# Attention in an adaLN block: row maxima over two PSUM banks at a time, and scores by single heads

### What is the reference?

```python
B, T, C = 2, 2048, 256          # H = 16 heads, hd = 16
h = _layernorm(x) * (1 + ca) + sa
qkv = h @ w_attn + b_attn       # -> q, k, v: B, H, T, hd
att = einsum('bhqd,bhkd->bhqk', q, k) * hd ** (-0.5)
att = where(causal, att, -inf)
y = softmax(att) @ v
x = x + ga * (y @ w_proj + b_proj)
...
x = x + gb * ffn(layernorm(x) * (1 + cb) + sb)
```

### What does the change do?

A unit of maxima now covers up to two banks: two heads of 512 or 384 keys, or all four heads of 256 or 128 keys. VectorE reduces it in one operation. The ring has two places of two banks (banks 3 to 6; three places in the ramp) instead of three of one bank. The scores are formed head by head into a ring of three banks (0 to 2), one head in each of the four slots of a step, and ScalarE takes one exponential for each head. The bank for the product with the values moves from 6 to 7. The values of the step before stay in slots 2 and 3.

```diff
@@ units and counts
             _keys = GT if _j < _qb else (_t + 1) * P
-            _n = GT // _keys
+            _n = min(QUAD, 2 * (GT // _keys))
             UNITS += [(_qb, _t, (_h, _n), _j, _keys, _j == _qb) for _h in range(0, QUAD, _n)]
-NS, NU, NP = len(STEPS), len(UNITS), 2 * len(STEPS)
+NS, NU, NE = len(STEPS), len(UNITS), QUAD * len(STEPS)
 SLOTS = 4
-MOD_AT = [30, 38, 46, 54]
+MOD_AT = [14, 18, 22, 26]
...
-            order.insert(last + TURN_AFTER, ("max", (1, qb)))
+            order.insert(last + TURN_AFTER // 2, ("max", (1, qb)))
...
-        sT = banks[:, 0:4, :]
-
-        RING = {False: [4, 5, 7], True: [4, 5, 7, 0, 1, 2, 3]}
-        o_ps = banks[:, 6, :]
+        SCORES = 3
+
+        RING = {False: [3, 5], True: [3, 5, 0]}
+        o_ps = banks[:, 7, :]
@@ max_unit
+                per = GT // keys
                 for i in range(nh):
-                    at = i * keys
+                    into, at = bank + i // per, i % per * keys
                     for c in STRIPS:
-                        mm = pe.matmul(banks[c:c + STRIP, bank, at:at + keys], ...
+                        mm = pe.matmul(banks[c:c + STRIP, into, at:at + keys], ...
@@ scores
-            def scores(s, p):
+            def scores(s, h):
                 qb, kt = STEPS[s]
-                lo = max(0, kt * P - qb * GT)
-                if kt == 0 and p == 0:
+                lo, e = max(0, kt * P - qb * GT), NE * G + QUAD * s + h
+                if kt == 0 and h == 0:
                     pe.wait_ge(rows_in[qb], 16 * (G + 1))
-                need(pe, exp_ok, NP * G + 2 * s + p - 1)
-                for h in (2 * p, 2 * p + 1):
-                    for c in STRIPS:
-                        mm = pe.matmul(sT[c:c + STRIP, h, lo:GT], k_in[...], q_in[...], start=True, stop=True,
-                                       tile_position=(0, c))
+                need(pe, exp_ok, e + 1 - SCORES)
+                for c in STRIPS:
+                    mm = pe.matmul(banks[c:c + STRIP, e % SCORES, lo:GT], k_in[...], q_in[...], start=True, stop=True,
+                                   tile_position=(0, c))
                 mm.then_inc(sT_mm, 1)
@@ tensor_part
                     if kind != "ramp":
-                        if k < 2:
-                            scores(s, k)
-                        elif s or kind != "first":
+                        scores(s, k)
+                        if k >= 2 and (s or kind != "first"):
                             values(pe, G, buf, s - 1, k - 2)
@@ vector_part
-                        dve.reduce_max(part_max[:, qb % 2, h0:h0 + nh, t, j:j + 1],
-                                       banks[:, bank, 0:nh * keys].rearrange("p (h k) -> p h k", h=nh),
-                                       AX.X).then_inc(ring_read, 1)
+                        per = GT // keys
+                        if per == 1:
+                            scored = banks[:, bank:bank + nh, 0:keys]
+                        else:
+                            scored = banks[:, bank:bank + nh // per, :].rearrange("p a (h k) -> p (a h) k", h=per)
+                        dve.reduce_max(part_max[:, qb % 2, h0:h0 + nh, t, j:j + 1], scored, AX.X).then_inc(ring_read, 1)
@@ scalar_part
-                for p in range(2):
-                    act.wait_ge(sT_mm, NP * G + 2 * s + p + 1)
-                    act.activation(probs[:, s % 2, 2 * p:2 * p + 2, lo:GT], sT[:, 2 * p:2 * p + 2, lo:GT], ACT.Exp)\
-                       .then_inc(exp_ok, 1)
+                for h in range(QUAD):
+                    e = NE * G + QUAD * s + h
+                    act.wait_ge(sT_mm, e + 1)
+                    act.activation(probs[:, s % 2, h, lo:GT], banks[:, e % SCORES, lo:GT], ACT.Exp).then_inc(exp_ok, 1)
```

More of the change, by code:

```diff
@@ L696, in sync_part @@
                         wait_apart(sp, qk_in[j], 16 * len(PIECES) * (G + 1), passed)
-                    wait_apart(sp, sT_mm, NP * G + 2 * s, passed)
+                    wait_apart(sp, sT_mm, NE * G + QUAD * s, passed)
                     load_pieces(sp, kept, qs_dram, ks_dram, G + 1, (place + 1) % BUFS, j, pieces)
@@ L700, in sync_part @@
                     sp.wait_ge(mod_mm, 2 * B)
-                    sp.wait_ge(sT_mm, NP * G + 2 * s)
+                    sp.wait_ge(sT_mm, NE * G + QUAD * s)
                     w = (w_gate.rearrange("(a p) c -> p a c", p=WR), w_up.rearrange("(a p) c -> p a c", p=WR),
@@ L736, in values @@
                 else:
-                    pe.wait_ge(exp_ok, NP * G + 2 * s + 2)
+                    pe.wait_ge(exp_ok, NE * G + QUAD * (s + 1))
             if lo == hi:
@@ L762, in max_unit @@
                 q0, first = uqb * GT + t * P, (buf + ahead) % BUFS * QUAD + h0
+                per = GT // keys
                 for i in range(nh):
-                    at = i * keys
+                    into, at = bank + i // per, i % per * keys
                     for c in STRIPS:
-                        mm = pe.matmul(banks[c:c + STRIP, bank, at:at + keys], q_in[0:KR, first + i, q0 + c:q0 + c + STRIP],
+                        mm = pe.matmul(banks[c:c + STRIP, into, at:at + keys], q_in[0:KR, first + i, q0 + c:q0 + c + STRIP],
                                        k_in[0:KR, first + i, j * GT:j * GT + keys], start=True, stop=not diagonal,
@@ L770, in max_unit @@
                         for c in STRIPS:
-                            mm = pe.matmul(banks[c:c + STRIP, bank, at + keys - P:at + keys], identb[:, c:c + STRIP],
+                            mm = pe.matmul(banks[c:c + STRIP, into, at + keys - P:at + keys], identb[:, c:c + STRIP],
                                            kept["mask_q"][:], start=False, stop=True, tile_position=(0, c))
@@ L784, in mod_row @@
                 mm.then_inc(mod_mm, 1)
-            def scores(s, p):
+            def scores(s, h):
                 qb, kt = STEPS[s]
-                lo = max(0, kt * P - qb * GT)
-                if kt == 0 and p == 0:
+                lo, e = max(0, kt * P - qb * GT), NE * G + QUAD * s + h
+                if kt == 0 and h == 0:
                     pe.wait_ge(rows_in[qb], 16 * (G + 1))
-                need(pe, exp_ok, NP * G + 2 * s + p - 1)
-                for h in (2 * p, 2 * p + 1):
-                    for c in STRIPS:
-                        mm = pe.matmul(sT[c:c + STRIP, h, lo:GT], k_in[:, buf * QUAD + h, kt * P + c:kt * P + c + STRIP],
-                                       q_in[:, buf * QUAD + h, qb * GT + lo:(qb + 1) * GT], start=True, stop=True,
-                                       tile_position=(0, c))
+                need(pe, exp_ok, e + 1 - SCORES)
+                for c in STRIPS:
+                    mm = pe.matmul(banks[c:c + STRIP, e % SCORES, lo:GT], k_in[:, buf * QUAD + h, kt * P + c:kt * P + c + STRIP],
+                                   q_in[:, buf * QUAD + h, qb * GT + lo:(qb + 1) * GT], start=True, stop=True,
+                                   tile_position=(0, c))
                 mm.then_inc(sT_mm, 1)
@@ L996, in part @@
                         diagonal = probs[:, s % 2, :, lo:lo + P]
-                        wait_apart(pool, exp_ok, NP * G + 2 * s + 2, passed)
+                        wait_apart(pool, exp_ok, NE * G + QUAD * (s + 1), passed)
                         pool.affine_select(out=diagonal, in_=diagonal, compare_op=ALU.is_ge, fill=0.0, base=0,
```

### What did one profiled run look like?

One profiled execution on the slowest core, in us unless ns is written; L12 is line 12 of the kernel. 1 busy time (PEld: TensorE's weight loads), 2 busy tenths in 40 slices (PEclk: granted clock), 3 DMA queues, 4 the chain that ended last, 5 costly groups with the idle time before them and its releaser, 6 DMA issues. The chain is left out here.

```text
span 1344.9 us, 43649 instructions
## 1 busy us (share of the span) xinstructions
PE 1263.0 (94%) x18856; PEld 760.5 (57%) x18856; DVE 1134.6 (84%) x2185; ACT 730.6 (54%) x995; POOL 300.3 (22%) x358
## 2 busy tenths in 40 slices
PE   7997799999999999999999999987877999999998
PEld 4654256655655655655556655643344666667665
DVE  3775999999999999999999999998608888888884
ACT  1552066766766766766766766754842333333332
POOL 1553010010010010010010010023432433333332
PEclk9998899999999999999999999997968999999999
DMA  3689131132132131131141131000011111111100
GB/s 94 204 239 247 49 78 32 23 82 53 24 82 53 24 81 53 24 81 32 23 81 32 23 81 32 8 11 5 7 33 32 36 46 36 35 47 35 39 24 20
DMA packets 90501, 75.27 MB, mean 56 GB/s; under 512 B 42200, under 2 KB 83162, under 8 KB 90330
## 3 DMA queue, kind: packets, MB, share of 16 engines
q1 hardware_dynamic: 86618, 69.57, 20.3%
q10 hardware_dynamic: 3712, 3.15, 0.9%
HBM read 47.13 MB, written 25.56 MB: 54 GB/s over the span
## 5 line engine op out<-in xcount | busy, mean ns | idle before, releaser
L842 DVE TENSOR_REDUCE part_max<-banks 128x1 f32<-128x512 f32 (+3 forms) x1120 | 700.2, 672 | 52.6 <-PE banks L771 28.0
L946 ACT ACTIVATE probs<-banks 128x1024 f32<-128x1024 f32 (+3 forms) x640 | 543.0, 898 | 269.2 <-PE banks L795 268.5
L766 PE MATMUL banks<-k_in,q_in 96*32 96x512 bf16 (+3 forms) x5120 | 446.0, 355 | 35.2 <-DVE part_max L842 27.6
L795 PE MATMUL banks<-q_in,k_in 99*32 99x512 bf16 (+3 forms) x5120 | 349.3, 350 | 3.9 <-ACT probs L946 2.5
L741 PE MATMUL banks<-probs,v_in 128*32 128x256 f32 (+2 forms) x4608 | 338.7, 370 | 3.3 <-POOL probs L998 2.6
L766 PEld LDWEIGHTS banks<-k_in,q_in 96*32 96x32 bf16 x5120 | 145.7, 96 | 162.2 <-DVE part_max L842 71.3
L998 POOL TENSOR_SCALAR_AFFINE_SELECT probs<-probs 128x512 f32<-128x512 f32 x128 | 81.5, 637 | 685.2 <-ACT probs L946 685.0
L795 PEld LDWEIGHTS banks<-q_in,k_in 99*32 99x32 bf16 x5120 | 130.3, 97 | 100.4 <-ACT probs L946 15.5
L741 PEld LDWEIGHTS banks<-probs,v_in 128*32 128x32 f32 x4608 | 134.0, 111 | 87.1 <-POOL probs L998 8.0
L771 PE MATMUL banks<-mask_q,identb 128*32 128x128 bf16 x2048 | 109.1, 224 | 0.0
L1386 PE MATMUL banks<-wdT_g,h2T 128*128 128x256 f32 (+1 forms) x384 | 94.8, 389 | 4.3 <-ACT h2T L1312 4.3
(11 more groups left out here) (134 smaller groups left out, 1118.1 us busy)
## 6 DMA issues: line engine op xcount, KB each, us to landing
q_in<-q_parts SPq DMA_DIRECT2D x48, 192.0 KB, 3.7
k_in<-k_parts SPq DMA_DIRECT2D x48, 192.0 KB, 3.8
q_parts<-spare SPq DMA_DIRECT2D x16, 384.0 KB, 5.4
k_parts<-spare SPq DMA_DIRECT2D x16, 384.0 KB, 6.0
v_rows<-spare SPq DMA_DIRECT2D x8, 512.0 KB, 6.8
v_stage<-v_rows SPq DMA_DIRECT2D x8, 512.0 KB, 4.3
y_rows<-ys SPq DMA_DIRECT2D x32, 128.0 KB, 2.1
yt<-y_rows SPq DMA_DIRECT2D x32, 128.0 KB, 2.1
```

Of the source, the lines that this page charges most:

```text
L766: mm = pe.matmul(banks[c:c + STRIP, bank, at:at + keys], q_in[0:KR, first + i, q0 + c:q0 + c + STRIP], k_in[0:KR, first + i, j * GT:j * GT ...
L795: mm = pe.matmul(sT[c:c + STRIP, h, lo:GT], k_in[:, buf * QUAD + h, kt * P + c:kt * P + c + STRIP], q_in[:, buf * QUAD + h, qb * GT + lo:( ...
L842: dve.reduce_max(part_max[:, qb % 2, h0:h0 + nh, t, j:j + 1], banks[:, bank, 0:nh * keys].rearrange("p (h k) -> p h k", h=nh), AX.X).then_ ...
L946: act.activation(probs[:, s % 2, 2 * p:2 * p + 2, lo:GT], sT[:, 2 * p:2 * p + 2, lo:GT], ACT.Exp)\
```

### What were the times without the change?

| | |
|---|---|
| median of 3 runs | 1349.85 us (1345.46 to 1350.63) |
| the profiled execution's own time | 1346.6 us |
| its span | 1344.9 us |
| TensorE busy (matmul) | 1263.0 us, 94% |
| VectorE busy | 1134.6 us, 84% |
| ScalarE busy | 730.6 us, 54% |
| GpSimd busy | 300.3 us, 22% |
| granted TensorE clock, mean | 0.973 |

### Faster or slower?

Run time went up by 5.3%.

The changed kernel took 1420.93 us (median of 4 runs, 1417.81 to 1422.01), 1.0532 times the kernel before (95% interval 1.0511 to 1.0553). With a fourth run the median before is 1347.72 us: 73 us more, against a forecast of 14 us less.

What follows compares the result with a forecast made beforehand. The prediction took TensorE, busy nearly all the time, and VectorE, about 94%, to fill the stretch from 250 to 850 us. Its terms, -28 - 3 + 5 + 12 = -14 us, gave 1336 us, range 1312 to 1360.

Steps and rivals of the forecast that it cites:

- Larger reductions unload VectorE by 5 us a quad: Maxima on VectorE: 72 reductions replace a quad's 140, saving 68 x 0.077 us = 5 us a quad, about 42 us in all.
- Less work for VectorE and four banks in flight instead of three give back 28 us of TensorE's waits: TensorE's waits for reductions: about 28 us of 38 us real waiting over eight quads should come back.
- The ramp, which VectorE alone sets, gets 3 us shorter: In the ramp: shorter VectorE work should give back 3 us.
- The last head's scores in the fourth slot make the values wait for the mask, 12 us in all: Narrow diagonal steps: the chain exponential, mask, values gets short; estimated cost 0.4 us for each of 32 diagonals, 12 us.
- strongest case for a slower kernel: Mask chain stalls TensorE on all four diagonal steps, about 1.2 us a diagonal or 38 us: 1362 us; slower overall 0.28.
- the gains of the two steps before: The 31 us of gain: 28 us of TensorE's waits for reductions and 3 us in the ramp.
- Four exponentials in place of two take 0.33 us more a step and cost 5 us in the last quad: ScalarE: 4 x 0.596 us against 2 x 1.025 us; cost 5 us over about 17 full steps in the last quad's second half.

### Why was the prediction wrong?

The change made the kernel 73 us slower, 1420.93 us against 1347.72 us, for two reasons, each shown by a run. The first is the ring of two coarse places: with TensorE's order of work kept and the same four banks used as four places of one bank, the changed kernel took 1374.48 us, 46 us less. The second is the chain from the last head's exponential over GpSimd's mask to the values: with the mask left out it took 1382.21 us, 39 us less. A quad of heads, 109.9 us instead of 100.9 us, got 5.4 us back by the first and 4.0 us by the second. 46 + 39 is more than 73; no run had both, and of the profiled differences 6.2 and 3.5 us lie ahead of the attention, where no edit acts. Undoing the change part by part gave the whole back: with the maxima as before in a ring of three one-bank places 1385.94 us, and with the scores early in four banks as well, only the single exponentials kept, 1345.62 us.

- *Larger reductions unload VectorE by 5 us a quad.* Right. VectorE's busy time fell from 94.4 to 90.0 us a quad. In a row, reductions of 1024 columns start 1.13 us apart where two of 512 took 1.22 us.
- *Less work for VectorE and four banks in flight instead of three give back 28 us of TensorE's waits.* This step failed, with the wrong sign: TensorE's waits for reductions rose from 57.6 to 79.5 us between 250 and 850 us, from 9.7 to 14.6 us a quad. The prediction counted the banks; what counts is when one comes free. A place of two banks is free only when all 1024 columns have been read, and the ring has only two. On the timeline TensorE stood idle for 0.56 us until a place had been read, with the next scores behind the maxima, and then VectorE for 0.60 us until the place was filled again. VectorE's waits for TensorE rose from 25 to 95 us (81 us in the run without the mask), and TensorE's waits ahead of the transposes of maxima from 9.5 to 26 us. That it is the places, and not the order of work in lumps of two banks, is shown by the run that kept the order: with one-bank places VectorE had more operations, waited only 48 us, and the kernel was 46 us faster than the change. Units of one bank spread as before in a ring of three gave 1385.94 us, also better than two coarse places with four banks.
- *The ramp, which VectorE alone sets, gets 3 us shorter.* This failed in the same way. From the first reduction to the first exponential it took 47.9 us instead of 43.9 us. VectorE was busy less, 40.5 us instead of 42.5 us, but waited more between its reductions. All three runs with coarse places took 46.9 to 47.9 us, all with one-bank units 43.4 to 44.1 us.
- *The last head's scores in the fourth slot make the values wait for the mask, 12 us in all.* The mechanism was right, the size was not. The wait was 35 us in that stretch instead of 6 us, 6.5 us a quad instead of 1.0 us, and taking the mask away gave 39 us. The prediction allowed 0.4 us for each of the 32 diagonals without a row that shows it; 39 us are 1.2 us a diagonal, about 1.0 us by the quads alone, near the 1.2 us that it put in its strongest case for a slower kernel. That case ended at 1362 us because it still held the gains of the two steps before.
- *Four exponentials in place of two take 0.33 us more a step and cost 5 us in the last quad.* This was misread, and not borne out. The sum took mean durations, but operations in a row overlap: two of 1024 columns took 1.94 us before, four of 512 took 2.06 us in a run that kept them, 0.12 us more. With single exponentials, one-bank maxima, early scores and four score banks the kernel took 1345.62 us, 0.9997 of before (0.9979 to 1.0016), and the last quad, from its first copy of a result to its last, 99.5 us instead of 101.0 us.

Moving the scores back into the first two slots did not repair the changed kernel. The wait for the mask disappeared, but with three score banks the fourth head then waited for the first head's exponential, 106 + 35 us of listed waits, and the time was 1429.28 us. So the place in the fourth slot is what three banks ask for, and three banks are what the two coarse places leave.

The Trainium skill, Perfetto Trace Analysis, section Optimizing Scalar/DVE Operations, says that grouping into larger operations can improve throughput "if the engine is saturated", and that "If Scalar/Vector aren't saturated, but are causing bubbles on other engines, breaking up instructions may allow work to be completed sooner". VectorE was busy 561 of 600 us before, so the first sentence seemed to fit, and VectorE's busy time did fall; but the kernel's time went the other way. In the changed kernel VectorE was busy 491 of 600 us and TensorE waited for it, and the run with the reductions broken up into one-bank places agrees with the second sentence, by 46 us.

What stays open: how much of the 46 us is the handshake ahead of maxima and how much the transposes of maxima, which take a whole coarse place for a small result; whether the four places or the pairing make the run with four one-bank places 11 us faster than the ring of three; and why the attention began 5.7 us later in the profiled execution of the changed kernel, in a part that no edit touches.

### What carries over to other kernels?

Count a ring in places that come free, not in banks: a larger operation on the reader's side can also make the writer's wait longer. Here VectorE was 94% and TensorE 98% busy between 250 and 850 us, and small places were worth more than fewer operations: the larger ones saved 4.4 us of VectorE's time a quad, and the coarse places cost 5.4 us of the kernel's. Take the cost of operations in a row from their spacing, not from their mean duration. When work is moved to a later slot, follow the longest chain that hangs on it, here exponential, mask, values on the narrowest steps, and compare its sum with the TensorE work that is left in between. A bank saved in one ring is taken from another: ask which order of work the smaller ring still allows.

### What did the runs show of the hardware that was not expected?

On ScalarE four exponentials of 512 columns in place of two of 1024 raised its busy time between 250 and 850 us only from 412.37 to 440.66 us for the same number of quads, 7%, though by the durations shown (4 x 598 against 2 x 1025 ns) it would be 17% on full steps: the operations of a row overlap, and busy time counts the overlap once. (These are the kernel before and the run that kept only the single exponentials.) Two of 1024 in a row took 1.94 us on the timeline before, and four of 512 took 2.06 us on that of the run with one-bank units, early scores and three banks, 6% more:

```profile
607.47 1.94 ACT L946 ACTIVATE probs<-banks 128x1024 f32<-128x1024 f32 x2 [1.27 <-PE banks L795]
```
```profile
645.66 2.06 ACT L949 ACTIVATE probs<-banks 128x512 f32<-128x512 f32 x4 [0.78 <-PE banks L795]
```
